# Grouped attention: values of two key-value heads projected together, 256 columns wide, in a loop of two turns of 32 steps

### Which function is being tuned?

```python
x = L0_attn_hidden_states                  # [4, 512, 256]
xn = _layernorm(x, axis=-1)
x = x + linear_attention(xn, ...) + ffn(xn, ...)

# ffn: grouped attention, then experts
H, HQ, HKV, D, E, K, I = 256, 16, 4, 128, 32, 4, 128
x = rmsnorm(hidden_states, ln1_w)
q = (x @ wq).reshape(B, S, HQ, D).transpose(0, 2, 1, 3)
k = (x @ wk).reshape(B, S, HKV, D).transpose(0, 2, 1, 3)
v = (x @ wv).reshape(B, S, HKV, D).transpose(0, 2, 1, 3)
...
q = q * cos + rotate_half(q) * sin
k = k * cos + rotate_half(k) * sin
k = jnp.repeat(k, HQ // HKV, axis=1)
v = jnp.repeat(v, HQ // HKV, axis=1)
scores = jnp.einsum('bhqd,bhkd->bhqk', q, k) / jnp.sqrt(jnp.float32(D))
scores = jnp.where(causal, scores, jnp.float32(-1000000000.0))
attn = jax.nn.softmax(scores, axis=-1)
o = jnp.einsum('bhqk,bhkd->bhqd', attn, v).transpose(0, 2, 1, 3).reshape(B, S, HQ * D)
x = resid + o @ wo
...   # rmsnorm, top-4 routing over 32 experts, expert MLPs, shared expert
```

### What does the change do?

The value weights of two key-value heads are loaded together, and each value matmul has 256 moving columns, 128 for either head. A value tile now holds 2 row blocks x 256 columns, still 2 KB in each partition, and takes 12 matmuls. Values of all 4 batches and both heads are kept in SBUF (`v` grows from 2 x 4 x 128 to 4 x 4 x 2 x 128 elements in each partition). A turn of the loop covers two heads in 32 steps, so the loop has two turns. The 8 value tiles of a turn are all made in its first 16 steps, two for each batch, at the second and third step of the batch; the other 16 steps have none, and none stands between k and q any more. K and q weights are still loaded and split for each head, at steps 0 and 16. To make room, the tile of zeros `gqa_zero` goes, and the cosine and sine table is cleared after its last use and stored in its place. The other parts of the kernel are not touched.

```diff
-        WQ, WK = C * REP * D, C * D
+        WQ, WK, WV = C * REP * D, C * D, C * 2 * D
         KV0, WV0 = WQ, WQ + WK
-        NS = B * REP
+        HALF = B * REP
+        NS, SETS = 2 * HALF, 2 * B
         cs = self.cs
         cosr, sinr = (sb(mem, n, [P, T], F32) for n in ("cosr", "sinr"))
-        raw = sb(mem, "gqa_raw", [P, WQ + 2 * WK], F32)
+        raw = sb(mem, "gqa_raw", [P, WQ + WK + WV], F32)
         rawo = sb(mem, "gqa_rawo", [P, REP, QD], F32)
-        w = [sb(mem, f"gqa_w_{s}", [P, WQ + 2 * WK], F32R) for s in ("hi", "lo")]
+        w = [sb(mem, f"gqa_w_{s}", [P, WQ + WK + WV], F32R) for s in ("hi", "lo")]
         wo = [sb(mem, f"gqa_wo_{s}", [P, REP, QD], F32R) for s in ("hi", "lo")]
         kT = [sb(mem, f"gqa_k_{s}", [P, 2, S], F32R) for s in ("hi", "lo")]
-        v = [sb(mem, f"gqa_v_{s}", [P, 2, TB, D], F32R) for s in ("hi", "lo")]
+        v = [sb(mem, f"gqa_v_{s}", [P, B, TB, 2, D], F32R) for s in ("hi", "lo")]
...
-        zero = sb(mem, "gqa_zero", [P, ZROWS * QD], F32)
+        assert ZROWS * QD == 2 * S
...
+        w_hi, w_lo = stage("gqa_w_hi_done", 5), stage("gqa_w_lo_done", 5)
+        wo_hi, wo_lo = stage("gqa_wo_hi_done", 2), stage("gqa_wo_lo_done", 2)
+        NR = SETS + NS
...
+        v_hi, v_lo, v_ps = steps("v_hi_done", 2, SETS), steps("v_lo_done", 2, SETS), steps("v_ps", 1, SETS)
...
+        def values_at(s):
+
+            return 2 * (s // REP) + s % REP - 1 if s < HALF and s % REP in (1, 2) else None
+
         def program(s):
 
-            if s == 0:
-                return [("s", -1), ("o", -3), ("k", 0), ("t", -2), ("v", 0), ("q", 0)]
-            if s == 1:
-                return [("q", 1), ("o", -2), ("t", -1), ("s", 0)]
-            if s == 2:
-                return [("q", 2), ("o", -1), ("s", 1), ("t", 0)]
-            own = [("k", s // REP), ("v", s // REP)] if s % REP == 0 else []
+            k = [("k", s // REP)] if s % REP == 0 else []
+            v = [("v", values_at(s))] if values_at(s) is not None else []
             x2 = [("x2", s // REP - 1)] if s % REP == REP - 1 else []
-            return own + [("q", s), ("s", s - 1)] + x2 + [("o", s - 3), ("t", s - 2)]
+            if s % HALF == 0:
+                return [("s", s - 1), ("o", s - 3)] + k + [("t", s - 2), ("q", s)]
+            if s % HALF == 1:
+                return [("q", s), ("o", s - 3), ("t", s - 2)] + v + [("s", s - 1)]
+            if s % HALF == 2:
+                return [("q", s), ("o", s - 3)] + v + [("s", s - 1), ("t", s - 2)]
+            return k + [("q", s)] + v + [("s", s - 1)] + x2 + [("o", s - 3), ("t", s - 2)]
...
-            at, width = {"k": (KV0, D), "v": (WV0, D), "q": (0, REP * D)}[kind]
+            at, width = {"k": (KV0, D), "v": (WV0, 2 * D), "q": (0, REP * D)}[kind]
...
-        zeros.append(zero[:, :])
...
-                with sp.Fori(0, HKV) as g:
-                    sp.wait_ge(*w_lo.before(g, 3))
-                    for name, at, width in (("wk", KV0, D), ("wv", WV0, D), ("wq", 0, REP * D)):
-                        src = ins[name].rearrange("(c p) n -> p c n", p=P)[:, :, bass.ds(g * width, width)]
-                        sp.dma_start(raw[:, at:at + C * width].rearrange("p (c n) -> p c n", c=C), src).then_inc(raw_in, 16)
-                    sp.wait_ge(*wo_lo.before(g, 1))
-                    src = ins["wo"][bass.ds(g * REP * D, REP * D), :].rearrange("(h p) n -> p h n", p=P)
-                    sp.dma_start(rawo[:, :, :], src).then_inc(rawo_in, 16)
+                with sp.Fori(0, HKV // 2) as g:
+                    for half in range(2):
+                        sp.wait_ge(*(w_lo.now(g, 3) if half else w_lo.before(g, 5)))
+                        for name, at, heads in (("wk", KV0, 1),) + ((("wv", WV0, 2),) if half == 0 else ()) + (("wq", 0, REP),):
+                            width = heads * D
+                            src = ins[name].rearrange("(c p) n -> p c n", p=P)[:, :, bass.ds((g * 2 + half) * (REP * D if name == "wq" else D), width)]
+                            sp.dma_start(raw[:, at:at + C * width].rearrange("p (c n) -> p c n", c=C), src).then_inc(raw_in, 16)
+                        sp.wait_ge(*(wo_lo.now(g, 1) if half else wo_lo.before(g, 2)))
+                        src = ins["wo"][bass.ds((g * 2 + half) * (REP * D), REP * D), :].rearrange("(h p) n -> p h n", p=P)
+                        sp.dma_start(rawo[:, :, :], src).then_inc(rawo_in, 16)
...
+                sp.wait_ge(zeroed, len(zeros) + 1)
                 for n in range(blank.shape[0]):
-                    sp.dma_start(blank[n], zero[:, :]).then_inc(cleared, 16)
+                    sp.dma_start(blank[n], cs[:, :, :].rearrange("p a s -> p (a s)")).then_inc(cleared, 16)
...
+                nc.gpsimd.memset(cs[:, :, :], 0.0).then_inc(zeroed, 1)
...
-                with pool.Fori(0, HKV) as g:
+                with pool.Fori(0, HKV // 2) as g:
                     for s in range(NS):
                         if s % REP == 0:
                             turn(g, "k", s // REP)
-                        if s == 0:
-                            normalise_rows(g, -1)
+                        if s % HALF == 0:
+                            normalise_rows(g, s - 1)
                         turn(g, "q", s)
-                        if s > 0:
+                        if s % HALF > 0:
                             normalise_rows(g, s - 1)
-                normalise_rows(HKV, -1)
...
+                def weights(g, half):
+
+                    act.wait_ge(raw_in, g * 80 + (80 if half else 48))
+
+                    act.wait_ge(*(r_ps.now(g, NR // 2) if half else r_ps.before(g, NR)))
+                    for kind, heads, ln in (("k", 1, self.ln1),) + ((("v", 2, self.ln1),) if half == 0 else ()) + (("q", REP, self.ln1q),):
                         for c in range(C):
                             here = slice(columns(kind, c).start, columns(kind, c, heads - 1).stop)
...
+                def values(g, n):
+                    act.wait_ge(*v_ps.of(g, n))
+                    for i in range(2):
+                        t = 2 * n + i
+                        nc.scalar.activation(v[0][:, n // 2, t % TB, :, :], tile("v", n)[:, i * 2 * D:(i + 1) * 2 * D].rearrange("p (h d) -> p h d", h=2), ACT.Copy, scale=self.r1[:, t:t + 1]).then_inc(v_hi.sem, 1)
...
+                with act.Fori(0, HKV // 2) as g:
                     for s in range(NS):
...
+                        if s % HALF == 0:
+                            weights(g, s // HALF)
+                            exponents(g, s - 1)
+                            high_out(g, s - 3)
+                            swap_halves(g, "k", s // REP)
+                            transposed(g, s - 2)
+                            high(g, "k", s // REP)
+                            swap_halves(g, "q", s)
+                            high(g, "q", s)
+                        elif s % HALF == 1:
+                            swap_halves(g, "q", s)
+                            high_out(g, s - 3)
+                            transposed(g, s - 2)
+                            if s < HALF:
+                                values(g, values_at(s))
+                            exponents(g, s - 1)
+                            high(g, "q", s)
                         else:
                             if s % REP == 0:
                                 swap_halves(g, "k", s // REP)
-                                values(g, s // REP)
                             swap_halves(g, "q", s)
+                            if values_at(s) is not None:
+                                values(g, values_at(s))
                             exponents(g, s - 1)
                             if s % REP == 0:
                                 high(g, "k", s // REP)
                             high(g, "q", s)
                             high_out(g, s - 3)
...
+                        if s % HALF == REP - 1:
+                            half = s // HALF
+                            act.wait_ge(rawo_in, g * 32 + 16 * half + 16)
+
+                            act.wait_ge(*x2_ps.of(g, B * half - 1))
                             nc.scalar.activation(wo[0][:, :, :], rawo[:, :, :], ACT.Copy).then_inc(wo_hi.sem, 1)
...
+                def weights(g, half):
+                    for i, (kind, heads, ln) in enumerate((("k", 1, self.ln1),) + ((("v", 2, self.ln1),) if half == 0 else ()) + (("q", REP, self.ln1q),)):
+                        dve.wait_ge(*w_hi.now(g, 3 * half + i + 1))
...
+                def values(g, n):
+
+                    dve.wait_ge(*v_hi.of(g, n))
+                    for i in range(2):
+                        t = 2 * n + i
+                        each = "p h d -> p (h d)"
+                        nc.vector.scalar_tensor_tensor(v[1][:, n // 2, t % TB, :, :].rearrange(each), tile("v", n)[:, i * 2 * D:(i + 1) * 2 * D], self.r1[:, t:t + 1], v[0][:, n // 2, t % TB, :, :].rearrange(each).bitcast(F32), ALU.mult, ALU.subtract).then_inc(v_lo.sem, 1)
...
```

(122 more changed lines are left out.)

13 lines of the change are left out of this document (1 added, 12 removed).

### Where does the old version spend its time?

How to read it: one execution, slowest core, us unless ns; L and a number is a source line. 1 busy time by engine, 2 the same in 40 slices (tenths; PEclk the granted TensorE clock), 3 DMA queues, 4 the chain that set the end, 5 groups by cost and what they waited for, 6 DMA issues and landing times. The chain is left out here.

```text
span 1540.5 us, 26455 instructions
## 1 busy us (share of the span) xinstructions
PE 1343.5 (87%) x7853; PEld 1170.8 (76%) x7853; DVE 1097.1 (71%) x2321; ACT 811.0 (53%) x1883; POOL 688.3 (45%) x737
## 2 busy tenths in 40 slices
PE   3899989998999899975235999979999999999996
PEld 3788868887888688863125999968888888888885
DVE  7688777886877688736524888878667776677665
ACT  3677666766766677634003778843334334333431
POOL 2455545554555455512775555566412322232221
PEclk8999999999999899997577999979999999999998
DMA  5200000000650000009323666663010111101003
GB/s 172 70 15 1 3 22 15 1 2 23 272 221 1 2 1 2 1 17 307 106 102 118 199 202 203 201 191 89 28 48 27 51 32 50 48 27 54 27 20 120
DMA packets 85572, 119.12 MB, mean 77 GB/s; under 512 B 7744, under 2 KB 67168, under 8 KB 85344
## 3 DMA queue, kind: packets, MB, share of 16 engines
q1 hardware_dynamic: 75872, 93.66, 19.1%
q0 software_dynamic: 7152, 22.03, 4.4%
q10 hardware_dynamic: 2448, 2.23, 0.4%
HBM read 64.80 MB, written 53.08 MB: 77 GB/s over the span
## 5 line engine op out<-in xcount | busy, mean ns | idle before, releaser
L933 POOL TENSOR_TENSOR gqa_prob<-gqa_prob,gqa_rinv 128x128 f32<-128x128 f32 (+3 forms) x260 | 213.6, 851 | 201.5 <-DVE gqa_rinv L1120 201.5
L459 POOL TENSOR_TENSOR lin_qn<-lin_q,lin_rn 128x512 f32<-128x512 f32 x64 | 75.4, 1179 | 300.4 <-DVE lin_rn L609 282.8
L985 ACT ACTIVATE gqa_prob<-ps,gqa_nmax 128x128 f32<-128x128 f32 (+3 forms) x260 | 133.8, 527 | 75.5 <-DVE gqa_nmax L1091 75.4
L926 POOL TENSOR_TENSOR gqa_t<-gqa_swap,sinr 128x512 f32<-128x512 f32 x80 | 104.6, 1308 | 110.9 <-ACT gqa_swap L972 110.9
L1091 DVE CUSTOM_DVE_ANT_0 ps<-ps,mask 128x128 f32<-128x128 f32 (+3 forms) x260 | 119.3, 516 | 8.4 <-PE ps L110 6.6
L108 PE MATMUL ps<-gqa_k_hi,gqa_q_hi 128*128 128x128 f32 (+3 forms) x260 | 89.9, 346 | 31.1 <-DVE gqa_q_lo L1114 14.5
L108 PE MATMUL ps<-lin_w_hi,lin_xT_hi 128*128 128x512 f32 x256 | 107.3, 419 | 7.9 <-DVE lin_w_lo L595 7.9
L1130 DVE TENSOR_TENSOR gqa_pT_lo<-ps,gqa_pT_hi 128x512 fp32r<-128x512 f32 (+1 forms) x198 | 105.8, 586 | 0.0
L109 PE MATMUL ps<-lin_w_lo,lin_xT_hi 128*128 128x512 f32 x256 | 104.2, 407 | 0.0
L110 PE MATMUL ps<-lin_w_hi,lin_xT_lo 128*128 128x512 f32 x256 | 103.6, 405 | 0.0
L601 DVE TENSOR_TENSOR lin_qk<-lin_q,lin_ksum 128x512 f32<-128x512 f32 x64 | 73.9, 1154 | 37.0 <-ACT lin_ksum L555 36.2
(11 more groups left out here) (319 smaller groups left out, 4578.2 us busy)
## 6 DMA issues: line engine op xcount, KB each, us to landing
expert_rows<-gqa_zero SPq DMA_DIRECT2D x35, 512.0 KB, 6.4
ex_rows<-expert_rows SPq DMA_DIRECT2D x70, 256.0 KB, 2.7
expert_out<-ex_y SPq DMA_DIRECT2D x68, 256.0 KB, 2.2
wd<-in_wed SPq DMA_DIRECT2D x4, 1024.0 KB, 10.6
moe_rows<-moe_sum ACTq DMA_DIRECT2D x17, 128.0 KB, 1.7
x<-in_x SPq DMA_DIRECT2D x4, 512.0 KB, 6.6
xn_rows<-xf SPq DMA_DIRECT2D x4, 512.0 KB, 2.9
gqa_raw<-in_wq SPq DMA_DIRECT2D x4, 512.0 KB, 4.5
```

Of the source, the lines that this page charges most:

```text
L459: nc.gpsimd.tensor_tensor(qn[:, t, :].rearrange(each, h=GH), q[:, t, :].rearrange(each, h=GH), rn[:, t, :].unsqueeze(2).to_broadcast([P, G ...
L926: nc.gpsimd.tensor_tensor(t2[:, r % 2, :], swap[:, r % 2, :], sinr[:, batch * S:(batch + 1) * S], ALU.mult).then_inc(t2_done.sem, 1)
L933: last = nc.gpsimd.tensor_tensor(at, at, rinv[:, n % 2, i:i + 1].to_broadcast([P, (i + 1) * P]), ALU.mult)
L985: nc.scalar.activation(prob[:, n % 2, off[i]:off[i + 1]], score(n, i), ACT.Exp, bias=nmax[:, n % 2, i:i + 1], scale=-1.0, accum_out=rsum[: ...
```

### How fast was the old version?

| | before |
|---|---|
| time, median of 3 runs | 1539.24 us (1534.95 to 1543.66) |
| span of the profiled execution | 1540.5 us |
| TensorE busy over the span | 1343.5 us (87%) |
| VectorE busy | 1097.1 us (71%) |
| ScalarE busy | 811.0 us (53%) |
| GpSimd busy | 688.3 us (45%) |

### Did it help?

Run time went down by 1.5%.

| | before | after |
|---|---|---|
| time, median of 4 runs | 1539.63 us (1534.95 to 1543.66) | 1518.01 us (1511.56 to 1519.33) |
| ratio | 1 | 0.9848 (95% interval 0.9821 to 0.9874) |
| span of the profiled execution | 1540.5 us | 1517.6 us |
| TensorE matmuls, busy | x7853, 1343.5 us | x7661, 1316.4 us |
| VectorE / ScalarE, busy | 1097.1 / 811.0 us | 1094.6 / 802.5 us |

The kernel became faster by 1.5%: 21.6 us between the medians, 22.9 us between the profiled executions. The first line of the page of the kernel after (busy us, share, instructions) shows what left: 192 matmuls, and 36 instructions on VectorE (2321 before) and 38 on ScalarE (1883 before).

What follows compares the result with a forecast made beforehand. The prediction took TensorE's queue to bound the grouped attention loop: 19 us fewer from halved value matmuls, less 5 us at group starts, other terms nothing or even, gave 14 us less and 1525 us, range 1513 to 1538 us.

Steps and rivals of the forecast that it cites:

- TensorE as the limit: In the grouped attention loop TensorE sets the pace, busy 150.10 of 160 us, so work leaving its queue shortens the stage.
- A matmul of 128 columns costs almost what one of 256 does: Value matmuls in grouped attention: 384 x 0.11 = 42.2 us against 192 x 0.12 = 23.0 us, 19 us less on TensorE.
- 5 us off for the starts of the groups: At four group starts, no values between k and q cover waits any more: some 1.3 us lost each, a guess.
- Loop returns taken as even with the larger clearing of tiles: Around the attention loop, two returns fewer were taken to offset the larger clearing of tiles ahead of it, net nothing.
- 19 - 5 + 0 = 14 us: Whole kernel: 19 us saved on value matmuls, 5 us off for group starts, nothing for the rest, 14 us faster.
- The other side: Groups without values become bound by GpSimd and VectorE, the clock falls more often: 1547 us; chance of slower 0.08.

### Why was the prediction right, and where it missed?

**Outcome.** The forecast was 1525 us in a range of 1513 to 1538 us, faster; measured were 1518.01 us against 1539.63 us. The main cause is the one it named: 192 value matmuls fewer in TensorE's queue, the engine that sets the pace of the attention stage. With only the width undone (128 columns, 384 matmuls, all else as changed) the attention stage grew by 17.3 us, of the 25.7 us that the whole change takes from it. The second cause is one that it counted as nothing: two returns of the loop fewer. A kernel with that alone had a stage 7.9 us shorter. The two add up to 25.2 us; 0.5 us are left for all else, and this is the net of a loss and a gain that are larger (below). The linear attention, whose code is the same, took 3.9 us longer in the profile after and the other parts 1.1 us less, which leaves 22.9 us between the spans.

**TensorE as the limit: right, except at the starts of the groups.** In a turn of the kernel before it was busy for 150.10 of 160 us and VectorE for 121.62. A later batch (four steps) of a group that lost its values went from 36.3 to 33.6 us, all of its 24 x 0.11 = 2.6 us of matmuls; the whole group went from 157.1 to 148.7 us, 8.4 of 96 x 0.11 = 10.6 us.

**A matmul of 128 columns costs almost what one of 256 does: right.** The steps between starts are 0.11 and 0.12 us in the traces, so 384 x 0.11 - 192 x 0.12 = 19.2 us. With the same number of matmuls and twice the columns (each wide value matmul made twice) the stage was 650.4 us against 649.1 us with narrow ones, and a later batch 38.4 us against 38.0 us. The Trainium skill, TensorE: Matmul & The Clock Gate, section Back-to-back issue gap, says that in a stream of weight loads and matmuls both set the spacing, with 81 ns at 128 columns and 131 ns at 512. Here the direction agrees, as the time grows far less than the columns, and the figures do not: in this kernel's float32r products 128 columns took 110 ns, and 512 columns about 230 ns, as the starts 191 us into the trace before show (191.22, 191.44, 191.67), and the measurement decides.

**5 us off for the starts of the groups: there is such a loss, but it was taken too small, and its reason is not shown.** The prediction took 1.3 us off at each of the four starts, since no value tile between k and q covers a wait there any more. From the splitting of the query weights to the queries of the fourth step, the groups with values went from 41.6 and 41.5 us to 44.7 and 44.3 us, and those without from 41.5 and 41.7 us to 40.7 and 39.9 us. By the count of matmuls it would have been 0.24 us more and 2.64 us less, so the four starts lost 8.1 us against the count. That the missing tile is the reason is not borne out: with one value tile put back between the transposes and the queries in the two groups that make values, these starts took 45.7 and 45.6 us, and the stage became 2.3 us longer (one run). Waits and the granted clock (0.66 there in the stretch of 65 to 75 us, 0.83 in the kernel after) both changed, and no run separates them.

**A gain that the prediction did not have: the later batches with values.** The three later batches of each group with values took 36.3 us before and 35.5 us after, although the 24 wide matmuls need 0.24 us more than the 24 narrow ones by the count; that is 1.0 us a batch, 6.1 us in six. The value tiles now stand between the queries and the scores, and are evicted in half as many instructions. The kernel with narrow value matmuls has both, and there 48 matmuls add 4.4 us to a batch (38.0 - 33.6) and not 48 x 0.11 = 5.3 us. Which of the two gives the gain, no run separates.

**Loop returns taken as even with the larger clearing of tiles: wrong, the larger miss.** With the loop alone changed to two turns of 32 steps the stage fell by 7.9 us, and the kernel took 1528.37 us against 1540.04 us (ratio 0.9933, 0.9912 to 0.9953). At the two places that lost their return it saved 6.9 us, about 3.4 us each; 1.6 us more lie behind the last queries, where both kernels leave the loop alike. The larger clearing shows no cost: the first group's query weights are split 35.1 to 36.0 us into the span with the larger buffers, and 34.9 and 35.5 us without. The evidence on the return stood in the trace before: there TensorE idled 1.85 us with no releaser, and ScalarE 1.92 us and then 1.28 us for a table load, 3.2 us in all; after it TensorE waited 1.77 us for `gqa_prob`. Then the granted clock fell: 0.66 over the 10 us from 199 us, while it had been 1.00 before the gaps. In the middle of a turn of 32 steps the table load and the idle time without releaser are gone, and the clock stays at 1.00 over the next 10 us. But the clock did not add to the price: the group that starts there took 157.0 us, against 157.1 us behind a return, since at full clock TensorE came sooner to its next wait for the rotated queries (3.59 us in place of 0.72 us). The Trainium skill, Runtime: NRT & Kernel Launch, section Instruction fetch mechanics, says that a taken branch to code outside the fetched window stalls until it is fetched. The 1.9 us on both engines agree with that, but no run here separates fetching from other costs of a return. The same skill, ScalarE: Activation LUTs, section What ACT_TABLE_LOAD costs, gives about 1283 ns for the load; the trace has 1.28 us.

**The sum.** The prediction had 19 - 5 + 0 = 14 us. By the parts of the stage it was 19.2 us by the count of matmuls, 8.1 us less at the starts, 6.1 us more in the later batches with values and 8.2 us more at the ends of the groups (6.9 us of them the two returns), with 0.3 us in the rest: 25.7 us. The deduction was too small by 3.1 us and two gains were missing; outside the stage some 4 us went back between the medians (1539.63 - 1518.01 = 21.6 us). That the time came within 7 us of the forecast owes something to luck, as these misses partly cancel.

**The other side.** The fear that groups without values would be bound by the chain through GpSimd and VectorE did not come true: such a group is the shortest, 148.7 us, with TensorE busy 138.04 of 148 us and VectorE 118.50.

### What carries over to other kernels?

Read what a matmul costs from the distance of two starts in a full queue: if 128 columns and 256 take nearly the same, halve the number of matmuls by joining operands that share their other side. Price a loop's return from the trace before calling it small: the idle time "issue" and the table load on ScalarE came to 3.2 us here, and a return cost 3.4 us. A fall of the clock after a gap is not a price by itself, if the engine would otherwise wait. And compare kernels part by part (start, steady batches, end): two experiments that add up to the whole, within 0.5 us, hid a loss of 8 us at the starts and a gain of 6 us in the batches.

### What did the runs show of the hardware that was not expected?

Twice the columns in the value matmuls (made twice at 256 against once at 128) cost 0.4 us in a batch that has 48 of them, 8 ns a matmul. A return of the loop costs some 3.4 us in a stage in which TensorE is over 90% busy, although TensorE's gap at the return is only 1.85 us. And the linear attention, with the same code in every kernel, took 472.5 and 474.7 us with the old buffers of the attention stage and 477.4 to 479.7 us with the new ones, which no experiment here explains.
